# The value projections of the first cross attention placed between the row-maximum products instead of four in a row

**Profile.** How to read it: one execution, slowest core, us unless ns; L and a number is a source line. 1 busy time by engine, 2 the same in 40 slices (tenths; PEclk the granted TensorE clock), 3 DMA queues, 4 the chain that set the end, 5 groups by cost and what they waited for, 6 DMA issues and landing times. The chain is left out here.

```text
span 1319.3 us, 24260 instructions
## 1 busy us (share of the span) xinstructions
PE 1141.8 (87%) x9378; PEld 762.4 (58%) x9378; DVE 931.1 (71%) x2072; ACT 695.7 (53%) x914; POOL 480.9 (36%) x306
## 2 busy tenths in 40 slices
PE   2858799999999544799999999999999999988597
PEld 1543555565555333466666766666666666668354
DVE  5856556677553455688778878877778777849666
ACT  1232566666667212266565755666656566650385
POOL 6107222211220100055556555565555556560000
PEclk9987799999999777699999999999999999989699
DMA  6003312233220220100101001010100000002040
GB/s 119 3 2 92 79 48 68 77 90 90 67 67 19 53 49 17 26 2 1 27 2 28 1 3 26 1 28 1 28 1 1 1 1 1 1 1 65 15 150 13
DMA packets 68039, 45.00 MB, mean 34 GB/s; under 512 B 28020, under 2 KB 61260, under 8 KB 67796
## 3 DMA queue, kind: packets, MB, share of 16 engines
q1 hardware_dynamic: 66316, 42.84, 13.0%
q10 hardware_dynamic: 1608, 0.62, 0.2%
HBM read 29.25 MB, written 4.63 MB: 26 GB/s over the span
## 5 line engine op out<-in xcount | busy, mean ns | idle before, releaser
L1265 POOL TENSOR_TENSOR x_sums<-x_sums,x_probs 120x800 f32<-120x800 f32 (+1 forms) x176 | 334.2, 1899 | 237.5 <-DVE x_probs_low L1506 236.8
L1420 ACT ACTIVATE x_probs<-psum,x_boost 120x800 f32<-120x800 f32 (+1 forms) x192 | 178.0, 927 | 237.8 <-PE psum L1356 237.7
L1476 DVE CUSTOM_DVE_ANT_0 x_junk<-psum,x_masked 100x480 f16<-100x480 f32 (+1 forms) x384 | 248.9, 657 | 55.8 <-PE psum L1291 45.4
L1506 DVE TENSOR_TENSOR x_probs_low<-x_probs,x_probs_high 120x800 f16<-120x800 f32 (+1 forms) x192 | 218.5, 1138 | 26.1 <-ACT x_probs_high L1426 22.8
L899 ACT ACTIVATE x_probs<-psum 120x800 f32<-120x800 f32 (+1 forms) x192 | 156.8, 837 | 101.5 <-PE psum L823 94.9
L942 DVE TENSOR_REDUCE x_max<-psum 128x1 f32<-128x480 f32 (+1 forms) x312 | 178.8, 649 | 27.9 <-PE psum L784 26.3
L1426 ACT ACTIVATE x_probs_high<-x_probs 120x800 f16<-120x800 f32 (+1 forms) x192 | 167.1, 870 | 6.2
L1291 PE MATMUL psum<-x_context_high,x_queries_high 128*100 128x480 f16 (+1 forms) x384 | 146.0, 384 | 12.6 <-DVE x_max L1476 11.9
L1320 PE MATMUL psum<-x_probs_high,x_values_high 120*128 120x400 f16 (+1 forms) x384 | 129.0, 336 | 1.6 <-DVE x_probs_low L1506 1.6
L1320 PE MATMUL psum<-x_probs_high,x_values_low 120*128 120x400 f16 (+1 forms) x384 | 127.9, 333 | 0.0
L1320 PE MATMUL psum<-x_probs_low,x_values_high 120*128 120x400 f16 (+1 forms) x384 | 127.8, 333 | 0.0
(11 more groups left out here) (224 smaller groups left out, 1721.5 us busy)
## 6 DMA issues: line engine op xcount, KB each, us to landing
context<-in_ctx SPq DMA_DIRECT2D x16, 480.0 KB
x_keys<-x_keys_high SPq DMA_DIRECT2D x64, 90.2 KB, 2.1
x_expert<-in_L_ffn_w SPq DMA_DIRECT2D x16, 256.0 KB, 5.8
expert_parts<-x_expert_halves SPq DMA_DIRECT2D x8, 512.0 KB, 6.7
expert_weights<-expert_parts SPq DMA_DIRECT2D x8, 512.0 KB, 5.5
context<-in_ctx SPq DMA_DIRECT2D x16, 242.0 KB
x_keys<-x_keys_low SPq DMA_DIRECT2D x32, 90.2 KB, 2.2
router_weight_rows<-router_rows SPq DMA_DIRECT2D x1, 2400.0 KB, 12.2
```

Source lines behind the costliest of these rows:

```text
L1265: ins = pool.tensor_tensor(dst, dst, src, ALU.add)
L1420: nc.scalar.activation(halves(probs[0:r, s % RING, :], HALF), ps[0:r, 2 * (s % 2):2 * (s % 2) + 2, 0:HALF], ACT.Exp, bias=boost[0:r, 0:1], ...
L1476: nc.vector.tensor_tensor_reduce(junk[:, scratch, 0:w], bank[0:S, 0:w], masked[0:S, u, o:o + w], 1.0, -3.0e38, ALU.add, ALU.max, mx[:, a, ...
L1506: nc.vector.tensor_tensor(plow[0:r, s % HALF_RING, :], probs[0:r, s % RING, :], phigh[0:r, s % HALF_RING, :], ALU.subtract).then_inc(sem(" ...
```

**Timings so far.**

| | before |
|---|---|
| time, median of 3 runs | 1322.36 us (1320.95 to 1324.96) |
| profiled execution, its own time | 1321.42 us |
| its span | 1319.3 us |
| mean granted TensorE clock | 0.934 |
| busy: TensorE / VectorE / ScalarE / GpSimd | 1141.8 / 931.1 / 695.7 / 480.9 us |
| one row maximum on VectorE (312 of them in the kernel) | 178.8 us, 649 ns each |
| the products for them on TensorE (312) | 109.2 us, 383 ns each |

**Task.**

```python
def _mha(q_in, k_in, v_in, Wq, Wk, Wv, bv, causal):
    q = jnp.einsum('bsd,hde->bhse', q_in, Wq)
    k = jnp.einsum('btd,hde->bhte', k_in, Wk)
    v = jnp.einsum('btd,hde->bhte', v_in, Wv) + bv[None, :, None, :]
    scores = jnp.einsum('bhse,bhte->bhst', q, k) * HEAD ** (-0.5)
    ...
    p = jax.nn.softmax(scores, axis=-1)
    o = jnp.einsum('bhst,bhte->bhse', p, v)
    ...
def _L0_xattn_ref(...):
    sa = _mha(x, x, x, Wq1, Wk1, Wv1, bv1, causal=True)
    x = _layernorm(sa + input_tensor, g1, be1)
    ca = _mha(x, encoder_output, encoder_output, Wq2, Wk2, Wv2, bv2, causal=False)
    x = _layernorm(x + ca, g2, be2)
    ...
x = x + tanh(g_xattn[0]) * _L0_xattn_ref(_layernorm(x), ctx_1024, ...)   # the change is in its ca
x = x + tanh(g_ffn[0])   * _L0_ffn_ref(_layernorm(x), ...)
x = x + tanh(g_xattn[1]) * _L1_xattn_ref(_layernorm(x), ctx_1024, ctx_1024, mask, ...)
x = x + tanh(g_ffn[1])   * _L1_ffn_ref(_layernorm(x), ...)
```

**Change tried.** The order of the job list changes, and nothing else of the work. Before, four "n" jobs stood ahead of the four "v" jobs and 35 behind them. After, the 39 "n" jobs are cut into five parts (7, 8, 8, 8, 8), and a "v" job stands between each part and the next. The number of jobs per step stays the same. TensorE also waits once, before the first score product of batch 0, until all four value tiles of batch 0 have been read out.

```diff
 TG = 3
+MAXIMA0 = [("n", h, c) for c in range(NC) for h in range(QB)]
+VALUES0 = TT // TG
 JOBS0 = ([("tr", q, 0) for q in range(TT // TG)] + [("k", c, 0) for c in range(NC)]
-         + [("n", h, c) for c in range(1) for h in range(4)] + [("v", q, 0) for q in range(TT // TG)]
-         + [("n", h, c) for c in range(NC) for h in range(QB) if c or h >= 4] + [("m", 0, 0)])
+         + [job for q in range(VALUES0) for job in share(MAXIMA0, q, VALUES0 + 1) + [("v", q, 0)]]
+         + share(MAXIMA0, VALUES0, VALUES0 + 1) + [("m", 0, 0)])
...
                                 pe.wait_ge(sem("x0_stacks_ready"), J * (b + 1))
+                            if s == 0 and first:
+
+                                pe.wait_ge(sem("x0_values_ready"), TT // TG)
```

**Estimate beforehand.** VectorE's maxima and TensorE's value jobs limit in turn, both on the path; 1.9 us of TensorE slack less 0.5 us for ScalarE gives 1.4 us per batch, 10 us over seven batches: 1312 us, range 1302 to 1321 us.

**Outcome.** Change in run time: +0.29%.

| | before | after |
|---|---|---|
| time, median of 12 runs each | 1323.30 us (1320.95 to 1324.96) | 1326.80 us (1323.71 to 1330.88) |
| ratio | | 1.0029, 95% interval 1.0015 to 1.0042 |
| first to eighth shift DMA (seven batches with jobs beside them) | 272.02 us | 275.53 us |
| period of one such batch, clock fully granted | 38.60 us | 39.06 us |
| VectorE from the first maximum of a batch to the last: busy / idle | 22.42 / 3.74 us | 22.73 / 3.89 us |

The change makes the kernel 0.29% slower, 3.5 us. In the profiled executions, one of each kernel, the stretch of the first cross attention grew by 275.53 - 272.02 = 3.51 us, as much as the median time. The profiled execution of after has a span of 1327.6 us, 8.3 us more than that of before; the rest of that lies in later stages, whose code is the same.

What follows compares the result with a forecast made beforehand.

Steps and rivals of the forecast that it cites:

- slack turned into time: First cross attention batches: VectorE reads waiting maxima during value jobs; about half of TensorE's 3.7 us waits, 1.9 us, is slack.
- Its 39.2 us per batch: Time of one batch with jobs beside it, taken as (253.36 - 135.73) / 3; seven such batches run.
- The term for ScalarE: Value banks freed by ScalarE only behind an exponential, so a turn of three banks can stall: 0.5 us off the slack.
- The way to the other side: Two-bank cushion: each value job stops VectorE, 1.3 us four times; 1.5 us more per batch, about 1333 us; chance slower 0.12.
- Batch 0: Jobs of batch 0 give nothing: VectorE already reads maxima almost without a gap there, 0.16 us idle.
- the added wait: TensorE's added wait in batch 0 is for values read out long before, so it was given no cost.

**Why the prediction was wrong.**

The prediction was 1312 us; the time rose from 1323.3 to 1326.8 us.

**The main cause.** VectorE takes the 39 row maxima of a batch one after another, and the next batch waits for the last. The spread order did not shorten VectorE's idle time: a value job (a value projection of three context tiles) cost 0.94 us of it when four stood in a row and 0.97 us when they stood apart, 3.74 us per batch in one break before and 3.89 us in six breaks after. Two maxima in a row overlap by about 0.08 us, and each further break loses that, so the busy time rose from 22.42 to 22.73 us. That is 0.46 us per batch, 39.06 instead of 38.60 us, over seven batches 3.2 of the 3.5 us.

**Why the breaks did not get shorter.** At each value job TensorE is slower than VectorE: with maxima over half of the columns, so that VectorE limits nothing, TensorE took 3.08 us for two steps with a value job, in which VectorE needs 2.27 us for its four whole maxima. So 0.8 us are lacking at each value job, most of the 0.9 to 1.0 us of idle time measured there. Only a stock of filled banks could bridge it, and two ordinary steps can use that stock up already: the values product (probabilities by values) puts 1.13 us between two row-maximum products, which is what two filled banks hold (2 x 0.57 us). With half of that product left out, in both orders, the spread order left 2.04 us idle against 3.40 and took 37.23 us per batch against 38.10. So the spreading pays once the values product is short; here it was not. When the work left out was given back to TensorE in another place (score products made twice), the two orders were level again, at 38.69 and 38.76 us per batch, though the idle time stayed lower in the spread order, 2.98 against 3.73 us: the shorter gap and the added slack share the gain, in parts that the runs do not fix. That the stock of banks is what limits follows from these intervals; no run changed the number of banks.

**The step that failed: slack turned into time.** The prediction said that VectorE would read waiting maxima while TensorE makes a value job. It put TensorE's real slack at 1.9 us per batch, about half of the recorded waits of its weight loads for maxima, and booked 1.4 us of it as gain, 10 us over seven batches; measured was a loss of 0.46 us per batch. The slack was nearly right: with halved maxima the period of the order of before fell from 38.60 to 36.99 us, by 1.6 us. But it comes as 0.20 us in each two ordinary steps (2.83 us of maxima against 2.63 us of TensorE's own work), and with three banks it was not kept for a value job some steps later. The prediction added idle times of two engines over a batch and set the smaller one as the gain, without asking whether the banks could store enough waiting work in between. (Its 39.2 us per batch holds the slower first batch, 40.37 us; the others took 38.60 us. Nothing in its sum hangs on that.)

**The term for ScalarE** was 0.5 us per batch, for value banks freed late. With ScalarE only marking these banks as free, without reading them out, the period of the spread order fell from 39.06 to 38.92 us: 0.14 us. Mis-sized, but of the right sign.

**The way to the other side** was named with its mechanism: two other banks as cushion, so that each value job stops VectorE by itself. It happened. Its size was off: 0.9 to 1.0 us for each job were measured, not 1.3, so about +0.5 us per batch with the lost overlap and not +1.5, and 1326.8 us instead of 1333.

**Batch 0**, for which the prediction expected nothing: its 39 maxima ran without a break, and the shift DMA behind them started at 135.66 instead of 135.73 us. Right, and so was the added wait, which costs nothing that shows.

**A part that a faster VectorE would not cure.** With maxima over half of the columns the spread order was still 0.23 us per batch slower than four value jobs in a row (37.22 against 36.99 us), so TensorE itself does worse with the value jobs apart. Whether the same 0.23 us are in the 0.46 us of the whole maxima is not shown, since another engine limits there. ScalarE's readout may be 0.14 us of it, as it was with whole maxima; what makes up the rest was not tried.

The Trainium skill, in "Trainium Kernel Development and Optimization", Best Practices, says that consistent bubbles can mean that SBUF or PSUM ran out. The traces agree in part: VectorE breaks off at every value job, and TensorE's weight loads wait for a bank (21.4 us for maxima in 250 us). But the number of turns does not set the idle time: cut into ten jobs, and so ten turns instead of four, the same value products left 4.19 us idle instead of 3.89. The Trainium skill gives PSUM eight banks of 512 float32 values ("PSUM — Partial Sum Buffer", Specifications). The kernel's own indices use all eight, four for the scores, one for the accumulated output and three for the jobs, so a fourth job bank was not tried.

**What to carry to other kernels.**

When two engines limit in turn, their idle times can only be set against each other if the waiting work can be stored in between: count the filled buffers, and what the longest ordinary gap already takes of them, before booking the smaller idle time as a gain. Here the values product put 1.13 us between two row-maximum products, as much as two banks held, and spreading four value jobs turned one break of 3.74 us into six of together 3.89 us. Halve the other engine's work in a throwaway run to see the pace and the slack of the first: with halved maxima TensorE took 2.63 us for two steps without a value job and 3.08 us with one, where VectorE needs 2.83 and 2.27 us for whole maxima. TensorE's recorded busy share, 37.27 of 40 us before, does not tell that.

**What the runs showed of the hardware.**

TensorE lost clock where it was given less to do. With half of the values products left out, the head of some batches ran at nearly half of the granted clock, which with the whole product was seen only in the first batch. The busy times by stretch, two batches of the kernel before with short products (stretch us, its length, busy us and instructions of TensorE, its weight loads, VectorE, ScalarE and GpSimd, the granted clock, DMA share, GB/s):

```profile
256.00:260.00 4.00, 2.34 (x27) 1.38 (x26) 0.00 (x0) 2.79 (x6) 3.86 (x3) 1.00 0.00 0
260.00:264.00 4.00, 4.00 (x8) 1.79 (x7) 1.03 (x2) 2.27 (x4) 2.94 (x2) 0.57 0.00 2
334.00:338.00 4.00, 2.33 (x25) 1.14 (x24) 0.00 (x0) 2.53 (x6) 3.78 (x4) 1.00 0.00 0
338.00:342.00 4.00, 3.42 (x27) 1.64 (x25) 1.98 (x3) 3.35 (x6) 2.77 (x1) 1.00 0.00 0
```

In one batch the granted clock fell to 0.57 of 2.4 GHz over 4 us, close to its lower level of 1.2 GHz, behind 4 us in which TensorE was busy for 2.34 us; in the other, behind 4 us with 2.33 us, it stayed at 1.00. The two batches took 39.30 us and 38.11 us from shift DMA to shift DMA, so the fall cost 1.2 us, and work taken from TensorE did not shorten the kernel in that order (ratio 0.9999). The same place of the batch in the kernel before, with the whole product, kept the clock:

```profile
256.00:260.00 4.00, 2.69 (x46) 1.98 (x45) 0.00 (x0) 3.26 (x6) 3.86 (x4) 1.00 0.00 0
260.00:264.00 4.00, 3.42 (x12) 1.52 (x11) 1.32 (x2) 3.10 (x6) 3.43 (x2) 1.00 0.01 2
```

Giving the work back elsewhere, as doubled score products, did not restore it: there the clock fell to 0.58 from 263 to 267 us, behind 4 us in which TensorE was busy for 2.34 us. The Trainium skill says that the chip sets TensorE's clock by how busy it has been ("TensorE: Matmul & The Clock Gate", Part 1: The HAM clock gate). The traces agree as far as this: the whole products, busy for 2.69 of 4 us, kept the clock at 1.00 at the same place of the batch, and the halved ones lost it in some batches. Why one batch lost it and the other did not, with 2.34 and 2.33 us, the busy times do not tell.

A maximum over 480 or 484 columns is recorded with 0.65 us (mean of the 39 of a batch: 651 ns), but in a run the next starts 0.57 us behind it. So VectorE's neighbouring reductions overlap by 0.08 us, and each break loses that overlap.
